# A graph network's stage 0: paced scatters, larger edge-sum instructions, one run of zeroing

**Profile.** One profiled execution on the slowest core, in us unless ns is written; L12 is line 12 of the kernel. 1 busy time (PEld: TensorE's weight loads), 2 busy tenths in 40 slices (PEclk: granted clock), 3 DMA queues, 4 the chain that ended last, 5 costly groups with the idle time before them and its releaser, 6 DMA issues.

```text
span 6733.0 us, 71466 instructions
## 1 busy us (share of the span) xinstructions
PE 5666.1 (84%) x25953; PEld 3278.0 (49%) x26124; DVE 2167.1 (32%) x7414; ACT 316.2 (5%) x856; POOL 4806.0 (71%) x4960
## 2 busy tenths in 40 slices
PE   0010560989999999999999999999999999999998
PEld 0010230655655555555555555555555555655555
DVE  8988010223343222212222333222223322222244
ACT  0000000000000000000000000000000000000000
POOL 4787777777767777777577676776767767677676
PEclk9999785999999999999999999999999999999999
DMA  9747340666687777688888888888888888888987
GB/s 356 283 169 307 97 143 1 200 179 197 208 267 224 213 203 219 191 302 288 288 296 285 296 291 296 282 286 295 297 287 294 289 291 290 283 297 292 313 292 235
DMA packets 607096, 1703.87 MB, mean 253 GB/s; under 512 B 133754, under 2 KB 352307, under 8 KB 505208
## 3 DMA queue, kind: packets, MB, share of 16 engines
q1 hardware_dynamic: 341738, 1338.11, 58.1%
q0 software_dynamic: 157616, 240.14, 12.5%
q10 hardware_dynamic: 107388, 120.98, 5.2%
HBM read 1476.66 MB, written 223.40 MB: 252 GB/s over the span
## 4 chain that ended last, share of the span: by engine, by line
PE 66%; POOL 18%; issue 7%; DMA 6%; DVE 3%; SPq 0%; POOLq 0%; ACT 0%; ACTq 0%; DVEq 0%
PE pwide L1122 37%; PE pwide L1118 15%; POOL counts L642 11%; PE pstep L1152 9%; DMA ring_f<-table,f_src 5%; POOL ring_f L686 5%; POOL weights L642 3%; PE pwide L1210 1%; DVE room L1312 1%; DVE lane_val L1317 1%; DVE room L1318 1%; PE pwide L1209 0%; PE pwide L1168 0%; PE pwide L1172 0%; PE pwide L1205 0%
## 5 line engine op out<-in xcount | busy, mean ns | idle before, releaser
L686 POOL DMA_INDIRECT ring_f<-table,f_src x3492 | 3314.5, 949 | 1357.1 <-issue 908.9
L1122 PE MATMUL pwide<-room,acc 128*128 128x512 f32 (+1 forms) x3920 | 1757.3, 588 | 21.0 <-DMA room<-weights 21.0
L1122 PE MATMUL pwide<-room,hcur 128*128 128x512 f32 (+1 forms) x3136 | 1401.6, 587 | 0.0
L1152 PEld LDWEIGHTS pstep<-hot,ring_f 128*128 128x128 f32 x7272 | 997.7, 192 | 680.8 <-issue 546.0
L1693 DVE TENSOR_SCALAR hot<-iota,f_win,f_wgt 128x64 f32<-128x64 f32 x2916 | 735.9, 335 | 1584.3 <-PE pstep L1152 1575.5
L1152 PE MATMUL pstep<-hot,ring_f 128*128 128x64 f32 x7272 | 971.6, 267 | 262.7 <-DMA ring_f<-in_x,f_src 179.9
L1118 PE MATMUL pwide<-room,hcur 128*128 128x512 bf16 (+2 forms) x2622 | 789.0, 368 | 355.0 <-DMA room<-counts 352.3
L642 POOL DMA_INDIRECT counts<-lane_val,lane_idx x725 | 806.4, 1112 | 334.5 <-issue 254.1
L1122 PEld LDWEIGHTS pwide<-room,acc 128*128 128x128 f32 x3920 | 704.5, 191 | 655.2 <-issue 605.8
L1118 PE MATMUL pwide<-room 128*128 128x512 bf16 (+2 forms) x2652 | 971.0, 367 | 2.8 <-issue 0.2
L1122 PEld LDWEIGHTS pwide<-room,hcur 128*128 128x128 f32 x3136 | 561.7, 191 | 502.9 <-issue 463.2
(11 more groups left out here) (329 smaller groups left out, 2448.7 us busy)
## 6 DMA issues: line engine op xcount, KB each, us to landing
room<-weights SPq DMA_DIRECT2D x693, 1024.0 KB
room<-counts SPq DMA_DIRECT2D x495, 512.0 KB
room<-weights SPq DMA_DIRECT2D x162, 768.0 KB
weights<-zz SPq DMA_DIRECT2D x56, 1792.0 KB
counts<-zz ACTq DMA_DIRECT2D x44, 1568.0 KB, 8.4
ring_f<-table,f_src POOLq DMA_INDIRECT x3492
room<-counts SPq DMA_DIRECT2D x100, 384.0 KB
room<-weights SPq DMA_DIRECT2D x63, 512.0 KB
```

Of the source, the lines that this page charges most:

```text
L686: pool.indirect_dma_start(out=ring_f[:, slot, :], out_offset=None, in_=rows_from[:, :], in_offset=bass.IndirectOffsetOnAxis(ap=f_src[:, c: ...
L1122: ins = pe.matmul(bank[:, 0:w * P], x_of(a)[:, first + o, :], room[:, n % SLOTS, o * w * P:(o + 1) * w * P], start=begins, stop=ends)
L1152: ins = pe.matmul(bank[:, low:low + WIN], row, one, start=begins, stop=ends and not own, skip_group_check=True)
```

**Timings so far.**

| what | us |
|---|---|
| time, median of 3 runs | 6730.97 |
| the profiled execution's own time | 6734.86 |
| its span | 6733.0 |
| first and last start of the 725 scatters into `counts` | 84.3 and 1173.0 |
| first and last start of the 21 gathers of edge runs | 204.6 and 232.5 |
| degree walk on VectorE, about | 294 to 437 |
| list 3's edge sums and indices on VectorE, about | 514 to 650 |
| VectorE's wait for list 3's edges before them | 36.8 |

**Task.**

```python
def _sage_conv(h, src, dst, Wl, bl, Wr):
    msgs = h[src]
    agg = jax.ops.segment_sum(msgs, dst, num_segments=N)
    deg = jax.ops.segment_sum(jnp.ones((src.shape[0],), h.dtype), dst, num_segments=N)
    agg = agg / jnp.maximum(deg, 1.0)[:, None]
    return agg @ Wl.T + bl + h @ Wr.T
...
for l in range(NUM_LAYERS):
    out = h @ W[l, 0]
    x = h
    for k in range(1, K + 1):
        x = jax.ops.segment_sum(w[:, None] * x[src], dst, num_segments=N)
        out = out + x @ W[l, k]
```

**Change tried.** GpSimd now makes 60 scatters ahead of its gathers of edge runs instead of 90, then 40 more ahead of the branch on the flag. Behind the flag every 16th scatter waits for the degree walk's steps (from scatter 112), for the units of the sweep's first three groups (from 368) and of the next groups (from 560). In `summed` eight shifts (four for list 3) are compared in one instruction and added up by reductions over a strided view. `summed(1)` moves behind the offsets of the edge runs. The tables are made by a few instructions in place of some hundred. SyncE zeroes `weights` in one go, ahead of list 3's loads.

```diff
-AHEAD_OF_ROWS = 90
+AHEAD_OF_ROWS = 60
-ZEROS_AHEAD = 30
+AHEAD_OF_FLAG = 100
+HOLD = 16
+WALK_HELD, SWEEP_HELD, LAST_HELD = 112, 368, 560
+SHIFTS = 8
...
+        def spread(v, at, *dims):
+            first = v[:, at:at + 1]
+            return bass.AP(tensor=first.tensor, offset=first.offset, ap=[list(first.ap[0]), *[list(d) for d in dims]])
...
             def fast():
                 wait_zeroed(sp, zeroed_counts, ZQ, EARLY.zeros_short)
-                zero(sp, LATE, weights, zeroed_weights, 1, 0, ZEROS_AHEAD)
+                zero(sp, LATE, weights, zeroed_weights, 1)
                 sp.wait_ge(lanes_free, 1)
                 lane_load(lanes[NC][1].bitcast(I32), d, LISTS[NC])
                 lane_load(lanes[NC][4].bitcast(I32), s, LISTS[NC])
                 lane_load(lanes[NC][6], A["edge_weight"], LISTS[NC])
-                zero(sp, LATE, weights, zeroed_weights, 1, ZEROS_AHEAD, LATE.zeros)
...
+            def held(n):
+                if n % HOLD == 0 and WALK_HELD <= n < SWEEP_HELD and n < WALK_HELD + HOLD * -(-TILES // 4):
+                    pool.wait_ge(pe_step, min(4 * ((n - WALK_HELD) // HOLD + 1), TILES))
+                if n % HOLD == 0 and SWEEP_HELD <= n < LAST_HELD:
+                    pool.wait_ge(unit_used, min(4 * ((n - SWEEP_HELD) // HOLD + 1), CUTS[1] * FROM[0].ng))
+                if n % HOLD == 0 and n >= LAST_HELD:
+                    pool.wait_ge(unit_used, min(CUTS[1] * FROM[0].ng + 4 * ((n - LAST_HELD) // HOLD + 1), (CUTS[2] - 2) * FROM[0].ng))
...
+            for i in range(AHEAD_OF_ROWS, AHEAD_OF_FLAG):
+                scatter(0, i)
             def fast():
-                for i in range(AHEAD_OF_ROWS, LISTS[0].lane):
+                for i in range(AHEAD_OF_FLAG, LISTS[0].lane):
+                    held(i)
                     scatter(0, i)
...
                     for i in range(LISTS[which].lane):
+                        held(sum(p.lane for p in LISTS[:which]) + i)
                         scatter(which, i)
...
-                for k in range(1, NEAR + 1):
-                    n = NEAR + p.lane
-                    link(V.tensor_tensor(eq[:, 0:n], key[:, 0:n], key[:, k:k + n], ALU.is_equal))
-                    add = eq
+                n, at_once = NEAR + p.lane, SHIFTS if which < NC else SHIFTS // 2
+                found = spread(hot_flat, 0, (n, at_once), (1, n))
+                for k in range(1, NEAR + 1, at_once):
+                    link(V.tensor_tensor(found, spread(key, 0, (0, at_once), (1, n)), spread(key, k, (1, at_once), (1, n)),
+                                         ALU.is_equal))
+                    later = spread(hot_flat, NEAR, (n, at_once), (1, p.lane))
                     if which == NC:
-                        add = mask
-                        link(V.tensor_tensor(mask[:, mid], eq[:, mid], wide[:, NEAR + k:NEAR + k + p.lane], ALU.mult))
-                    V.tensor_tensor(val, val, add[:, mid], ALU.add)
-                    link(V.tensor_tensor(lost[:, mid], lost[:, mid], eq[:, NEAR - k:NEAR - k + p.lane], ALU.add))
+                        some = spread(oflat, 1792, (p.lane, at_once), (1, p.lane))
+                        link(V.tensor_tensor(some, later, spread(wide, NEAR + k, (1, at_once), (1, p.lane)), ALU.mult))
+                        later = some
+                    earlier = spread(hot_flat, NEAR - k, (n - 1, at_once), (1, p.lane))
+                    V.reduce_sum(mask[:, mid], later.rearrange("p k l -> p l k"), axis=mybir.AxisListType.X)
+                    link(V.reduce_sum(eq[:, mid], earlier.rearrange("p k l -> p l k"), axis=mybir.AxisListType.X))
+                    V.tensor_tensor(val, val, mask[:, mid], ALU.add)
+                    link(V.tensor_tensor(lost[:, mid], lost[:, mid], eq[:, mid], ALU.add))
...
-            dve.wait_ge(lanes_in, 16 * LOADS)
-            summed(1)
...
             dve.sem_inc(off_ready, 1)
-            for which in range(2, NC):
+            dve.wait_ge(lanes_in, 16 * LOADS)
+            for which in range(1, NC):
                 summed(which)
...
-                for t in range(TILES):
...
-                    V.tensor_copy(walk_wgt[:, t * SPAN:t * SPAN + n], pwide[:, 1536 + at:1536 + at + n])
-                    ins = V.tensor_scalar(f_dst[:, t, 0:n], pwide[:, at:at + n], float(t * P), None, ALU.subtract)
...
+                for b in range((TILES - 1) // (2 * some)):
...
+                    V.tensor_copy(walk_wgt[:, 2 * some * SPAN * b:2 * some * SPAN * (b + 1)].rearrange(
+                        "p (q h c) -> p q h c", h=2, c=SPAN), spread(banks, 1536 + 512 * b, *of))
+                    V.tensor_tensor(f_dst[:, tiles_of, :].rearrange("p (q h) c -> p q h c", h=2), spread(banks, 512 * b, *of),
+                                    spread(base, 2 * some * b, (2, some), (1, 2), (0, SPAN)), ALU.subtract)
```

More of the change, by code:

```diff
@@ L355, in program @@
         assert 1792 + 4 * steps <= TILES * D
-        hot_tile = [hot[:, :, :].rearrange("p s d -> p (s d)")[:, i * SPAN * 64:(i + 1) * SPAN * 64].bitcast(BF16).rearrange(
+        hot_flat = hot[:, :, :].rearrange("p s d -> p (s d)")
+        hot_tile = [hot_flat[:, i * SPAN * 64:(i + 1) * SPAN * 64].bitcast(BF16).rearrange(
             "p (s d) -> p s d", d=P) for i in range(2)]
@@ L435, in ways, with zero @@
                 program_of(Way())
-        def zero(eng, split, matrix_, zeroed, deep, begin, end):
-            for i in range(begin, end):
+        def spread(v, at, *dims):
+            first = v[:, at:at + 1]
+            return bass.AP(tensor=first.tensor, offset=first.offset, ap=[list(first.ap[0]), *[list(d) for d in dims]])
+        def zero(eng, split, matrix_, zeroed, deep):
+            for i in range(split.zeros):
                 if i >= deep:
@@ L696, in whole @@
             def whole(way):
-                pool.wait_ge(scattered[0], AHEAD_OF_ROWS * 16)
+                pool.wait_ge(scattered[0], AHEAD_OF_FLAG * 16)
                 pool.wait_ge(pad_out, 48)
@@ L1309, in summed @@
                 link(V.memset(lost, 0.0))
-                for k in range(1, NEAR + 1):
-                    n = NEAR + p.lane
-                    link(V.tensor_tensor(eq[:, 0:n], key[:, 0:n], key[:, k:k + n], ALU.is_equal))
-                    add = eq
-                    if which == NC:
-                        add = mask
-                        link(V.tensor_tensor(mask[:, mid], eq[:, mid], wide[:, NEAR + k:NEAR + k + p.lane], ALU.mult))
-                    V.tensor_tensor(val, val, add[:, mid], ALU.add)
-                    link(V.tensor_tensor(lost[:, mid], lost[:, mid], eq[:, NEAR - k:NEAR - k + p.lane], ALU.add))
+                n, at_once = NEAR + p.lane, SHIFTS if which < NC else SHIFTS // 2
+                assert at_once * n + NEAR <= SPAN * P and at_once * p.lane <= TILES * D - 1792
+                found = spread(hot_flat, 0, (n, at_once), (1, n))
[3 more added lines that the diff above has]
+                    later = spread(hot_flat, NEAR, (n, at_once), (1, p.lane))
+                    if which == NC:
+                        some = spread(oflat, 1792, (p.lane, at_once), (1, p.lane))
[6 more added lines that the diff above has]
+                    link(V.tensor_tensor(lost[:, mid], lost[:, mid], eq[:, mid], ALU.add))
             def place(which):
@@ L1494, in tables @@
                 V.tensor_copy(f_wgt[:, :], pwide[:, 1536:1536 + MOST * CHP])
-                for t in range(TILES):
[L1496 to L1499, removed]
-                    V.tensor_copy(walk_wgt[:, t * SPAN:t * SPAN + n], pwide[:, 1536 + at:1536 + at + n])
-                    ins = V.tensor_scalar(f_dst[:, t, 0:n], pwide[:, at:at + n], float(t * P), None, ALU.subtract)
-                    if side == 0 and p < MOST:
-                        ins = V.scalar_tensor_tensor(f_win[:, p, :], pwide[:, at:at + CHP], float(t * P), lows[:, 0, :],
-                                                     ALU.subtract, ALU.subtract)
+                base = dtmp[:, 0, :]
+                link(V.tensor_scalar(base, iota[:, 0:TILES], float(P), None, ALU.mult))
+                banks = pwide[:, :]
+                some = 4 * RB
+                for b in range((TILES - 1) // (2 * some)):
+                    tiles_of = slice(2 * some * b, 2 * some * (b + 1))
+                    of = (CHP, some), (WALK, 2), (1, SPAN)
+                    V.tensor_copy(walk_wgt[:, 2 * some * SPAN * b:2 * some * SPAN * (b + 1)].rearrange(
+                        "p (q h c) -> p q h c", h=2, c=SPAN), spread(banks, 1536 + 512 * b, *of))
+                    V.tensor_tensor(f_dst[:, tiles_of, :].rearrange("p (q h) c -> p q h c", h=2), spread(banks, 512 * b, *of),
+                                    spread(base, 2 * some * b, (2, some), (1, 2), (0, SPAN)), ALU.subtract)
+                assert (TILES - 1) % (2 * some) == 0 and MOST <= some
+                V.tensor_copy(walk_wgt[:, (TILES - 1) * SPAN:(TILES - 1) * SPAN + last], pwide[:, 2560:2560 + last])
```

(4 more changed lines are left out.)

**After the run.** The kernel needs nearly the same time, 0.5% more.

The changed kernel took 6766.24 us (median of 8 runs, 6762.71 to 6773.31), the kernel before 6731.74 us (8 runs beside them): ratio 1.005, 95% interval 1.0039 to 1.0061, so some 26 to 41 us slower. 6716 us was forecast, with a range up to 6742.

What follows compares the result with a forecast made beforehand. GpSimd's scatters were taken to bound this part. Gains of 13 and 11 us, less 13 us, plus about 4 us for shorter list stretches, made 15 us less: 6716 us, range 6690 to 6742.

Steps and rivals of the forecast that it cites:

- What bounds this part: Counts-matrix stage: GpSimd's scatters bound it; TensorE and VectorE idle 160 us during the last 125; last scatter at 1173 us.
- The holds hardly bind: Waits of GpSimd's scatters: should hardly delay, as 16 scatters take 20 us at least and four walk steps 11.5 us.
- The walk starts near 245 us: Degree walk on VectorE: would start near 245 us instead of 294, but delay GpSimd just as much.
- The one gain that was priced: List 0's shifts on VectorE: from 47 us to about 35, by fewer fixed costs.
- Scatters start 13 us earlier: Start of GpSimd's scatters: some 13 us earlier, because list 0's shifts shrink.
- 11 us gained by 100 scatters ahead of the flag: GpSimd between edge-run gathers and flag: loses its roughly 11 us of standing, with 100 scatters placed ahead.
- Two-operand instructions hold a scatter up, casts do not: Scatters beside VectorE work: 1.67 us under two-operand instructions against 0.96 us under casts.
- the row given for the cast: Trace row cited for scatters beside VectorE casts: 0.96 us, as evidence that casts do not hold a scatter up.
- Large comparisons pass one scatter each, reductions pass them freely, 1.55 to 1.6 us per scatter in the sums: Lists 1 to 3: comparisons of 2.3 to 2.9 us slow scatters from 1.37 to 1.42 us each, some 20 us lost.
- 13 us net: Scatters during the sums of lists 1 to 3: some 20 us lost, a third given back by quicker sums.
- The zeroing in one go is off the path: First sweep: comes 100 us earlier without gain, since groups 3 and 7 wait for scatters.
- The named way to the other side: Half-speed strided reductions delay flag and walk some 40 us; GpSimd stands at scatter 112; about 6750 us; slower given 0.20.

**Why the prediction was wrong.**

The main cause of the measured outcome is the hold ahead of scatter 112. It waits for the fourth step of a degree walk that does not begin before 296.6 us, GpSimd stands still for 36.7 us, and it is GpSimd's scatters that stage 0 waits for. With the waits for the walk taken out of the changed kernel its time was that of the kernel before (6739.05 against 6739.15 us side by side, ratio 0.9998), and the last scatter came 30.9 us earlier; with these waits alone added to the kernel before it took 0.3% more (6758.51 us beside the same 6739.15 us).

- What bounds this part: right. GpSimd's scatters into the counts matrix do; the last one moved by 29.6 us, and the span by 32.3 us.
- The holds hardly bind: wrong, and this is the step that made a loss of it. The argument compared rates inside the walk (16 scatters take longer than four steps), and there the holds do not bind. But a hold compares places, and scatter 112 (counted from 0) is reached at 272.8 us, 24 us ahead of the walk's first comparison and 36 us ahead of its fourth step. In the kernel before the 16 scatters 112 to 127 had started between 276.6 and 301.0 us, most of them 1.3 us apart; in the changed one they ran inside the walk at 2.87 us each. By the end of the walk the changed kernel was 18 scatters behind the kernel before, and some 21 behind the same kernel without the holds.
- The walk starts near 245 us: wrong, it started at 296.6 us (296.9 us before), and the failure of the holds hangs on it. The fourth step came 12.7 us behind the walk's start; from 245 us that makes an estimated 258 us, ahead of scatter 112, and the hold would have cost nothing. No run made the walk start earlier. The one gain that was priced, list 0's shifts, was to take them from 47 to about 35 us, and they took 47.8 us. The strided reductions run at 1.87 to 1.92 ns an element, not at the comparisons' 1.12 ns, and two of them for each comparison take up what 95 fewer instructions save. The sums of lists 1 and 2 saved nothing either (56.1 and 49.6 us busy before, 59.8 and 49.5 us after), and the flag was set 6.0 us later. The tables did shrink, from 10.3 to 4.6 us (280.1 to 290.4 us, and 285.6 to 290.2 us). Their 96 small instructions have a mean of 171 ns, 16 us in all, but start 0.09 us apart and overlap, so there was never that much to save. These 5.7 us only cancelled the 5.5 us by which VectorE came to them late. The prediction gives no sum for the rest of its 49 us.
- Scatters start 13 us earlier: wrong for the same reason (85.6 us against 84.3 us). This is the second term of the sum that failed. The last scatter was forecast 15 us earlier and came 29.6 us later, a miss of 44.6 us: 30.9 us are the hold, and the other 13.7 us are nearly the size of this term; what the remaining terms add to it was not measured one by one.
- 11 us gained by 100 scatters ahead of the flag: right in kind. GpSimd no longer stood there, and scatter 111 came 3.3 us ahead of the kernel before, 8 us better than with the larger sums alone.
- Two-operand instructions hold a scatter up, casts do not: right, though the row given for the cast does not show it, as its scatter (451.19 us) starts 0.02 us behind the cast's end. The same trace has one wholly under a cast, started at 447.95 us under the cast of 447.85 us, which took 0.96 us.
- Large comparisons pass one scatter each, reductions pass them freely, 1.55 to 1.6 us per scatter in the sums: right, 1.56 us was measured over list 3's. The price was near, too: 13 us net were forecast, and with the larger sums alone the last scatter came 10.9 us later and the kernel took 0.16% more.
- The zeroing in one go is off the path: right as far as it was tested, since no run changed it alone. It brought the first sweep forward by 43 us (666.1 to 623.3 us) and not by 100, and moved list 3's sums back by 108 us. Without the walk's holds GpSimd was 24.7 us ahead of the kernel before at scatter 320, when only that one had list 3's sums behind it, and 1.9 us ahead at scatter 460, with both through them: the sums' cost moved and did not go. TensorE stood 96.8 us in the first sweep, waiting for ScalarE, which waited for VectorE; the sweep had to wait for list 1's scatters until 916 us anyway.
- The named way to the other side, half-speed reductions and a stand at scatter 112 with about 6750 us, is what happened. It was given one chance in five and priced 16 us too low; how long a wait it reckoned with is not said.

The rule of the Trainium skill that bears on the reductions is in "SBUF — State Buffer", section "Door 1: The DMA port swizzle", its note on 16-byte cachelines: accesses within one line run at full bandwidth, and each that goes to a new line pays a penalty, so that f32 can be strided for free only as far as four values. The measurements agree in kind: a reduction took 1.13 ns an element side by side, and no difference is left between 28 bytes (1.85 ns) and 1 KB (1.87 ns). But 12 bytes, three values, were not free: 1.34 ns.

On the held-up scatters, the Trainium skill says in "GPSIMD Engine Reference", section "1. Specifications", that GpSimd shares its SBUF interfaces with VectorE and meets instructions there that have two SBUF inputs; the trace agrees, since comparisons held a scatter up (2.60 us) and reductions of 4.1 us did not (0.96 us).

**What to carry to other kernels.**

A pacing wait is priced where the waiting engine reaches it, not by comparing the two rates: read from the trace when it gets there and when the awaited count is reached, and multiply the gap out in work lost, above all on the engine that bounds the stage. Merging instructions removes fixed cost only while the merged one keeps its rate: measure the strided reduction first, and remember that a mean duration times a count overstates what overlapping small instructions cost. An instruction off the path can still slow the path through what the two share, as the two-input comparisons did for the scatters under them.

**What the runs showed of the hardware.**

- VectorE's reduction of f32 depends on the distance of the elements added: 1.13 ns each with eight adjacent (1.11 ns with four), 1.34 ns at 12 bytes, 1.85 ns at 28 bytes, 1.87 to 1.92 ns at 1 KB. A comparison with two inputs writes adjacent f32 results at 1.12 ns, and results 16 or 32 bytes apart at 1.86 to 1.88 ns.
- A scatter on GpSimd that starts under a two-input VectorE instruction ends about 0.8 us behind that instruction, up to 4.44 us in all; two such instructions back to back let one scatter through each. One that had begun 0.02 us ahead of a comparison (446.69 us against 446.71 us) took its usual 0.96 us in the kernel before, and that comparison its usual 1.10 us: neither waited for the other's end.
- TensorE's granted clock over the walk was 0.50 (its lower level) in the profiled execution of the changed kernel and 1.00 in that of the kernel before, and the walk was no longer for it: VectorE's comparisons, 2.95 us each in both, set its pace. It does not go with the wait: the changed kernel with the shifts side by side waited too and had 1.00, and the changed kernel without the walk's holds had 0.50. What decides it was not tried.
